# TensorE's attention program written out for all 64 tiles, in a cross-attention and mixture-of-experts kernel

## The chip, the core and the metric

The kernel runs on one core of one Trainium2 chip. The metric is the device time of one execution in microseconds (us). The engines are named as in the profile: PE is TensorE (PEld its weight loads), DVE is VectorE, ACT is ScalarE, POOL is GpSimd, SP is SyncE. A letter q behind an engine (DVEq, PEldq) is that engine's sequencer, which reads its instructions, computes registers, branches and waits on semaphores. Each engine has a program of its own, and the programs meet only in semaphores.

## What is computed

16 batches of 512 rows with 256 features attend to 1601 memory rows each, with only the 32 largest scores of a row kept; then follows a feed-forward layer with 16 experts, of which each row takes two, and a shared one.

```python
q = layernorm(x) @ Wq.T + bq;  k = ctx @ Wk.T + bk;  v = ctx @ Wv.T + bv
scores = einsum('btd,bsd->bts', q, k) / sqrt(256)        # 16 x 512 x 1601
vals, idx = top_k(scores, 32)                            # all others become -inf
x = x + softmax(masked scores) @ v @ Wo.T + bo
h = layernorm(x)
shared = silu(h @ Sg) * (h @ Su) @ Sd
probs = softmax(h @ Wr); two largest experts per row, weighted by their probabilities
x = x + shared + sum over the two of p * (silu(h @ Wg[e]) * (h @ Wu[e]) @ Wd[e])
```

All is in float32.

## The kernel before

The rows are cut into 64 tiles of 128, four to a batch (`TPB = 4`, `NT = 64`). The attention handles one tile per step. In step t (batch b, tile j of the batch, `par` the parity of the batch) the engines do, for different tiles at once:

- PE (its `step` at L1249) multiplies tile t's queries by the memory of its batch: 16 products into `scoreP`, in four chunks (L1258, recorded at L1180 in the helper `product`). For tile t-2 it turns the probabilities (L1264) and weighs the memory rows with them (L1270), for tile t-3 it projects the result (L1311, also L1180). In the last step of a batch (j = 3) it also makes the next batch's queries (`query`, L1235) and turns the next batch's memory (`turn_mem`, L1223). Product n of the first tile of a batch waits for these copies (L1257).
- ACT copies the scores from PSUM to `work` in two pieces (L730, L733), takes the exponentials (L767, L772) and copies every turned tile.
- DVE finds the 32 largest scores of a row in four rounds of MAX8 (L985 in the first round, L999 after it) and MATCH_REPLACE8 (L993, L1003), each over 1601 elements. Its first MAX8 of a tile waits for ACT's second copy (L980). Small operations for the residual, the layer norms and the routing lie between the rounds; L959 is the last of them in the last tile of a batch.
- POOL subtracts the rest from the probabilities (L568), makes row constants and scatters rows to the experts' lists.
- SP loads the memory of the batches, two batches ahead.

Every engine runs these steps through one helper, `walk` (L343), which is handed that engine's `step`. It writes out the first 16 tiles (`LEAD` = 2 pairs of batches), then has a hardware loop over pairs of batches (`Fori(2, 7)`: 5 passes of 8 steps, tiles 16 to 55), then writes out the tiles from 56 on and 8 more steps in which the pipeline runs empty. The five passes have four taken branches back, behind tiles 23, 31, 39 and 47. Within the loop, t and b are registers: semaphore values are computed by register instructions. The loop's own register instructions and its branch are recorded at L350. `turn` counts the uses of the two `turnP` buffers; `walk` sets its base anew in each pass (`turn.at`).

After the attention come the plan of the expert tiles, 144 expert tiles through `ewalk` (L361: 24 steps written out, a loop of 5 passes of 24 steps at L365, 6 steps more), and the shared expert with the final sum through `swalk` (L371, its loop at L375).

Of the kernel before, what the change touches and what calls it, by code (L numbers as in the profile page):

```python
# [18 lines left out]
TPB = 4  # L19
# [30 lines left out]
def xattn_moe_kernel(nc, x, ctx_1024, Wq, bq, Wk, bk, Wv, bv, Wo, bo, Wr, Wg, Wu, Wd, Sg, Su, Sd, out):  # L50
    B, T, D = x.shape
    S = ctx_1024.shape[1]
    E, _, F = Wg.shape
    FS = Sg.shape[1]
    DC = D // P
    FC = FS // P
    NT = B * T // P
# [45 lines left out]
    with ExitStack() as ctx:  # L103
# [239 lines left out]
        def walk(eng, step, turn=None):  # L343
            for t in range(LEAD * PAIR):
                step(t, t // TPB, t % TPB, t // TPB % 2)
            if turn:

                first, per = turn.n, 2 * BATCH_TURNS
                odd = first % 2
            with eng.Fori(LEAD, NP - 1) as p:  # L350
                if turn:
                    turn.at(p * per + (first - odd - LEAD * per), odd)
                for j in range(PAIR):
                    step(p * PAIR + j, p * 2 + j // TPB, j % TPB, j // TPB)
                assert turn is None or turn.n == per + odd
            if turn:
                turn.at((NP - 1 - LEAD) * per + first - odd, odd)
            for t in range(NT - PAIR, NT + 2 * TPB):
                step(t, t // TPB, t % TPB, t // TPB % 2)
# [808 lines left out]
        def _(pe):  # L1168
# [35 lines left out]
            turn = Count()  # L1204
# [142 lines left out]
                    pe.wait_ge(s_cum, 5 * B - 4 + TPB)  # L1347
                    product(scoreP[:, 0:E], [(ones[:], cum[:, TPB, :])]).then_inc(s_count, 1)

            walk(pe, step, turn)  # L1350

            pe.wait_ge(s_turnread, turn.now())

# [132 lines left out]
```

## Time and profile before

| | |
|---|---|
| time, median of 3 runs | 1634.15 us (1632.89 to 1635.14) |
| the profiled execution's time | 1635.94 us |
| its span, first to last instruction | 1634.2 us |
| mean granted clock of TensorE | 0.963 |
| attention, first scores to the last tile's | 34 to 1093 us |
| expert tiles and shared expert | some 1160 us to the end |
| PE busy | 1510.5 us, 92% of the span |
| DVE busy | 1308.0 us, 80% |
| ACT busy | 843.7 us, 52% |
| POOL busy | 715.3 us, 44% |

The page counts as busy only work on data; register, branch and semaphore instructions are not in it. The ends of matmuls are modelled, so neighbouring ones overlap in a list of times. The releaser of an idle stretch is inferred from semaphore events; "issue" means that the engine waited for nothing that the profile shows. A row with `x2` and more in a timeline is several instructions merged, and its second number is their time together.

### The profile page before, as it was taken

To read this page: it belongs to the slowest core of one execution; us is meant where nothing else is said; L and a number is where in the kernel's file an instruction comes from. 1 tells how busy PE (TensorE), PEld (TensorE's weight loads), DVE (VectorE), ACT (ScalarE), POOL (GpSimd) and SP (SyncE) were. 2 spreads that over 40 slices of the span, in tenths; PEclk is the share of its full clock that TensorE was granted. 3 is DMA by queue.
4 is the path that set the end of the run, shared out by engine and by line. 5 is a ranking of instruction groups with operands and counts; after the bars stand their busy time and mean duration, and the time that the engine had idled before them with its cause. 6 is when DMAs were issued, how large, how long until landed. Compare 5 with 4: busy or idle time off the path is not lost.

```text
span 1634.2 us, 30760 instructions
## 1 busy us (share of the span) xinstructions
PE 1510.5 (92%) x8549; PEld 1170.3 (72%) x8550; DVE 1308.0 (80%) x2247; ACT 843.7 (52%) x1609; POOL 715.3 (44%) x930
## 2 busy tenths in 40 slices
PE   6789999999899899989989999996399999989997
PEld 4567878778687677767868778776377777755664
DVE  0999999999899989989989999994444444458877
ACT  3446666666566656556656666653154555522211
POOL 3334354655446545555554655545400000037775
PEclk9899999999999999999999999997599999999999
DMA  5001102012020120201202012022554444424444
GB/s 165 1 1 54 50 13 72 27 54 80 15 67 27 55 80 14 67 25 56 80 15 67 27 54 67 14 65 88 178 158 139 147 151 141 129 81 142 144 133 147
DMA packets 111593, 126.19 MB, mean 77 GB/s; under 512 B 10295, under 2 KB 103278, under 8 KB 111470
## 3 DMA queue, kind: packets, MB, share of 16 engines
q1 hardware_dynamic: 77230, 71.08, 14.3%
q0 software_dynamic: 12352, 33.59, 6.6%
q10 hardware_dynamic: 21888, 19.93, 3.6%
q8 instruction: 71, 1.16, 0.3%
q14 instruction: 52, 0.43, 0.1%
HBM read 78.42 MB, written 46.14 MB: 76 GB/s over the span
## 4 chain that ended last, share of the span: by engine, by line
PE 48%; issue 27%; DVE 20%; ACT 2%; POOL 2%; DVEq 1%; DMA 1%; SPq 0%; ACTq 0%; POOLq 0%
PE scoreP L1180 23%; DVE work L1003 6%; PE pvP L1270 6%; PE outP L1180 4%; PE pvP L1180 4%; DVE work L993 4%; DVE best L985 3%; PE turnP L1180 3%; DVE best L999 3%; PE turnP L1223 2%; PE turnP L1396 2%; POOL expert_in L559 1%; PE turnP L1264 1%; PE scoreP L1409 1%; PE turnP L1425 1%
## 5 line engine op out<-in xcount | busy, mean ns | idle before, releaser
L1270 PE MATMUL pvP<-probT,mem 128*128 128x128 f32 (+1 forms) x3328 | 427.0, 276 | 0.0
L1270 PEld LDWEIGHTS pvP<-probT,mem 128*128 128x128 f32 (+1 forms) x3328 | 405.1, 193 | 3.8 <-ACT probT L756 0.2
L1180 PE MATMUL scoreP<-memT,qT 128*128 128x512 f32 (+1 forms) x1024 | 363.9, 508 | 15.6 <-issue 13.9
L999 DVE MAX8 best<-work 128x8 f32<-128x1601 f32 x192 | 349.7, 1821 | 11.2 <-DVE work L993 3.0
L1003 DVE MATCH_REPLACE8 work<-best,work 128x1601 f32<-128x1601 f32 x192 | 347.6, 1811 | 0.4 <-issue 0.4
L568 POOL TENSOR_TENSOR work<-work 128x1024 f32<-128x1024 f32 (+1 forms) x128 | 220.2, 1741 | 215.7 <-ACT work L772 214.1
L1180 PEld LDWEIGHTS scoreP<-memT,qT 128*128 128x128 f32 x1024 | 191.3, 192 | 166.1 <-issue 142.5
L642 POOL DMA_INDIRECT work<-expert_out,gidx x128 | 126.3, 987 | 330.6 <-issue 311.1
L756 ACT ACTIVATE probT<-turnP 128x512 f32<-128x512 f32 (+1 forms) x256 | 124.8, 514 | 126.8 <-PE turnP L1264 126.7
L985 DVE MAX8 best<-work 128x8 f32<-128x1601 f32 x64 | 116.2, 1816 | 52.4 <-ACT work L733 52.4
L1079 DVE SCALAR_TENSOR_TENSOR xnT<-xnT,scoreP 128x128 f32<-128x128 f32 x144 | 41.4, 287 | 142.8 <-ACT xnT L822 142.8
L559 POOL DMA_INDIRECT expert_in<-xn,slot_i x128 | 129.2, 1009 | 45.4 <-issue 32.0
L730 ACT ACTIVATE work<-scoreP,rowc 128x1024 f32<-128x1024 f32 x64 | 71.3, 1114 | 149.7 <-PE scoreP L1180 139.3
L1264 PE MATMUL turnP<-ident,work 128*128 128x128 f32 (+1 forms) x832 | 125.4, 278 | 17.6 <-POOL work L568 17.6
L1264 PEld LDWEIGHTS turnP<-ident,work 128*128 128x128 f32 (+1 forms) x832 | 101.0, 144 | 28.5 <-POOL work L568 18.9
L767 ACT ACTIVATE work<-work,negmax 128x1601 f32<-128x1601 f32 x64 | 103.8, 1621 | 27.6 <-DVE work L1003 27.6
L993 DVE MATCH_REPLACE8 work<-best,work 128x1601 f32<-128x1601 f32 x64 | 115.9, 1811 | 0.0
L1180 PE MATMUL scoreP<-mem,Sgu_sb 128*128 128x512 f32 x256 | 112.8, 593 | 0.8 <-ACT mem L852 0.8
L772 ACT ACTIVATE work<-work,negmax 128x1601 f32<-128x1601 f32 x64 | 103.7, 1620 | 0.0
L1180 PE MATMUL scoreP<-work,qT 128*128 x288 | 89.5, 393 | 8.1 <-issue 6.1
L822 ACT ACTIVATE xnT<-scoreP 128x128 f32<-128x128 f32 x144 | 39.9, 277 | 94.0 <-PE scoreP L1180 94.0
L1180 PE MATMUL scoreP<-mem,qT 128*128 x288 | 88.4, 390 | 0.0
(167 smaller groups left out, 2205.9 us busy)
## 6 DMA issues: line engine op xcount, KB each, us to landing
mem<-in_ctx_dram SPq DMA_DIRECT2D x16, 1536.0 KB
mem<-expert_in SPq DMA_DIRECT2D x144, 128.0 KB, 2.0
expert_out<-work ACTq DMA_DIRECT2D x144, 128.0 KB, 1.7
res<-in_x_dram SPq DMA_DIRECT2D x16, 512.0 KB, 7.0
out_dram<-res SPq DMA_DIRECT2D x15, 512.0 KB, 3.3
expert_in<-xn,slot_i POOLq DMA_INDIRECT x128, 2.4
memT<-in_L_ffn_Wd_dram SPq DMA_DIRECT2D x2, 1024.0 KB, 8.3
work<-expert_out,gidx POOLq DMA_INDIRECT x128, 2.8
```

The source lines that it names most:

```text
L559: nc.gpsimd.indirect_dma_start(out=expert_in[:, :], out_offset=bass.IndirectOffsetOnAxis(ap=slot_i[:, q, n, k:k + 1], axis=0), in_=xn2[:, ...
L568: nc.gpsimd.tensor_tensor(prob[:, a:z], prob[:, a:z], rest[:, j % 2, a:z], ALU.subtract).then_inc(s_masked, 1)
L642: nc.gpsimd.indirect_dma_start(out=gath[:, h * TPB + r, k, :], out_offset=None, in_=expert_out[:, :], in_offset=bass.IndirectOffsetOnAxis( ...
L756: nc.scalar.activation(probT[0:r, g[0]:g[-1] + 1, :], src[0:r, 0:len(g) * P].rearrange("p (c n) -> p c n", n=P), ACT.Copy).then_inc(s_turn ...
L767: nc.scalar.activation(rest[:, q, :], rest[:, q, :], ACT.Exp, bias=negmax[:, q:q + 1]).then_inc(s_exp, 1)
L985: nc.vector.max(best[:, q, 0:8], score[:, q, :]).then_inc(s_topk, 1)
L993: nc.vector.match_replace(rest[:, q, :], best[:, q, 0:8], score[:, q, :], GONE).then_inc(s_topk, 1)
L999: nc.vector.max(b8, rest[:, q, :]).then_inc(s_topk, 1)
L1003: nc.vector.match_replace(rest[:, q, :], b8, rest[:, q, :], GONE).then_inc(s_topk, 1)
L1180: mm = pe.matmul(to, lhsT, rhs, start=(n == 0), stop=(n == len(terms) - 1))
L1264: mm = pe.transpose(to[0:rows(c), n * P:(n + 1) * P], prob[:, c * P:c * P + rows(c)], ident[:])
L1270: mm = pe.matmul(pvP[:, h * P:(h + 1) * P], mem[0:rows(c), mq, c, h * P:(h + 1) * P], probT[0:rows(c), c, :], start=(c == 0), stop=(c == S ...
```

## The change

TensorE's call of `walk` is replaced by a plain Python loop over all 64 tiles and the 8 steps behind them. Its step function is the same, and it is called with the same tiles in the same order; t, b and all semaphore values are now constants, and `turn` counts on without being set. DVE, ACT and POOL still call `walk`, and SP's loop stays as it is, so they have the loop over pairs of batches as before.

```diff
                     pe.wait_ge(s_cum, 5 * B - 4 + TPB)
                     product(scoreP[:, 0:E], [(ones[:], cum[:, TPB, :])]).then_inc(s_count, 1)
 
-            walk(pe, step, turn)
+
+            for t in range(NT + 2 * TPB):
+                step(t, t // TPB, t % TPB, t // TPB % 2)
 
             pe.wait_ge(s_turnread, turn.now())
```

## Rows read from the trace of the kernel before

**Rows 1.** The page: busy time by engine, and the granted clock in 40 slices.
```profile
PE 1510.5 (92%) x8549; PEld 1170.3 (72%) x8550; DVE 1308.0 (80%) x2247; ACT 843.7 (52%) x1609; POOL 715.3 (44%) x930
PEclk9899999999999999999999999997599999999999
```

**Rows 2.** Stretches: from:to, length, busy PE, PEld, DVE, ACT, POOL, clock, DMA.
```profile
173.52:239.32 65.80, 64.96 (x413) 52.34 (x412) 64.72 (x93) 41.68 (x71) 28.36 (x40) 1.00 0.11 34
305.12:370.68 65.56, 64.64 (x412) 52.10 (x411) 64.59 (x94) 41.54 (x71) 36.44 (x49) 1.00 0.15 50
370.68:436.60 65.92, 61.64 (x389) 49.49 (x388) 64.58 (x93) 39.25 (x67) 36.42 (x49) 0.96 0.16 50
433.39:442.47 9.08, 9.08 (x26) 5.16 (x27) 3.23 (x5) 2.09 (x3) 3.77 (x5) 0.73 0.13 46
```

**Rows 3.** Waits from 298 to 978 us: total, times, longest; DVE's, then PE's.
```profile
DVE best L985 <- ACT work L733: 21.5, 4, 5.8
...
PE scoreP L1180 <- issue: 13.9, 4, 3.6
```

**Rows 4.** Timeline of PE behind tiles 23 and 55: start, length, instruction.
```profile
429.62 0.44 PE L1270 MATMUL pvP<-probT,mem 65*128 65x128 f32 x2
433.39 8.07 PE L1180 MATMUL scoreP<-memT,qT 128*128 128x512 f32 x16 [3.33 <-issue]
...
977.31 0.44 PE L1270 MATMUL pvP<-probT,mem 65*128 65x128 f32 x2
977.59 5.57 PE L1180 MATMUL scoreP<-memT,qT 128*128 128x512 f32 x16
```

**Rows 5.** Timeline of DVE behind tiles 23, 47 and 55.
```profile
436.41 0.28 DVE L959 TENSOR_REDUCE slot<-onehot 128x128 f32 x1
442.47 1.83 DVE L985 MAX8 best<-work 128x8 f32<-128x1601 f32 x1 [5.79 <-ACT work L733]
...
847.34 0.28 DVE L959 TENSOR_REDUCE slot<-onehot 128x128 f32 x1
852.83 1.83 DVE L985 MAX8 best<-work 128x8 f32<-128x1601 f32 x1 [5.22 <-ACT work L733]
...
984.10 0.28 DVE L959 TENSOR_REDUCE slot<-onehot 128x128 f32 x1
984.30 1.82 DVE L985 MAX8 best<-work 128x8 f32<-128x1601 f32 x1
```

**Rows 6.** PE's branches of L350: duration ns shortest/median/longest, first and last start us.
```profile
L350 PEldq COMPARE_BRANCH  x5: 83/3638/3816, 429.6 to 977.3; - x5
```

**Rows 7.** DMA queues from 161 to 298, then 434 to 571 us: packets, MB, share.
```profile
q8 instruction: 7, 0.11, 0.3%
...
q8 instruction: 8, 0.13, 0.4%
q14 instruction: 5, 0.04, 0.1%
```

**Rows 8.** DVE's sequencer at L350 behind tiles 23 and 47, and at L983.
```profile
L350 DVEq COMPARE_BRANCH  x1: 63/63/63, 435.0 to 435.0; - x1
L350 DVEq FUSED_REGOPS  x1: 81/81/81, 437.9 to 437.9; - x1
...
L350 DVEq COMPARE_BRANCH  x1: 63/63/63, 845.9 to 845.9; - x1
L350 DVEq FUSED_REGOPS  x1: 74/74/74, 848.6 to 848.6; - x1
...
L983 DVEq ALU_OP  x1: 40/40/40, 442.3 to 442.3; - x1
```

**Rows 9.** The expert loop: PE's branches; one pass; the only instruction queue from 1256 to 1434.
```profile
L365 PEldq COMPARE_BRANCH  x5: 76/207/242, 1256.7 to 1434.1; - x5
...
1257.00:1301.00 44.00, 41.73 (x216) 33.10 (x215) 18.71 (x72) 22.47 (x72) 0.00 (x0) 0.96 0.46 143
...
q14 instruction: 1, 0.01, 0.0%
```

## The prediction, made before the changed kernel had run

> **What bounds the kernel now.** The change touches one engine's program in the attention, tiles 16 to 55. So I read first the shares of the page, then the stretches of four tiles, then the waits inside the loop, and last both timelines at the seams of the loop.
>
> The page shows two engines near their limit, PE at 92% and DVE at 80% of the span [rows 1]. That is an average over stages. In the attention alone, in a stretch of four tiles (one batch) without a branch, DVE is busy 64.6 of 65.6 us and PE 64.6 [rows 2]. Both look full, so the share of busy time can't say who leads. The waits can: from 298 to 978 us, some 680 us, DVE waits for another engine on only one edge, its first MAX8 of a tile for ACT's second copy of the scores, 21.5 us in 4 times; PE has in the same time 13.9 us of "issue" in 4 times ahead of its score products [rows 3]. Four is the number of taken branches back, and both timelines put the stalls there. Behind tile 23 PE ends its last product at 430.06 us (429.62 + 0.44) and begins the next scores at 433.39; behind tile 55, where the loop is left and no branch is taken, the same two stand 977.31 + 0.44 and 977.59, with no pause [rows 4]. DVE pauses 5.79 us and 5.22 us behind tiles 23 and 47 and not at all behind tile 55, where MAX8 starts 0.20 us after L959 started [rows 5]. So outside the seams DVE sets the pace of the attention: written out, 65.80 us per batch, in the loop 65.56 and 65.92 [rows 2]. At a seam PE is late, and DVE stands.
>
> **The change, part by part.** *PE's four taken branches go.* Where the loop is left DVE's step from L959 to MAX8 is 0.20 us; at the seams it is 6.06 (442.47 - 436.41) behind tile 23 and 5.49 behind tile 47 [rows 5]. DVE's idle time at the four is 21.5 us [rows 3]; with the 0.08 us by which MAX8 begins before L959's end in the smooth case, four times, what PE's seams cost is 21.8 us. The slow products are in this already.
>
> *What is late next at the same place.* DVE keeps its loop, and its own branch. It is read at 435.0 us, while the engine still has work until 436.69 (436.41 + 0.28), and DVE's next instruction, the loop's register step, starts at 437.9; behind tile 47 the two are 845.9 and 848.6 [rows 5, 8]. So DVE's own branch costs 2.9 and 2.7 us, now hidden under the wait for PE. What is behind it: two more register or semaphore steps, which I put at 0.2 us from durations of 0.04 to 0.08 us each, then L983 at 442.3 and MAX8 at 442.47, 0.2 us more [rows 5, 8]. MAX8 could then start at 438.3 behind tile 23, 1.9 us after L959, and at 849.0 behind tile 47, 1.7 us after. The two seams between have 10.5 us of idle time together (21.5 - 5.79 - 5.22), much like the last, and I give them 1.9 each. The sum of what DVE's branch leaves is 1.9 + 1.9 + 1.9 + 1.7 = 7.4 us against 0.8 in the smooth case. PE's scores are ready before that: the smooth case lets MAX8 start 6.71 us after PE's first product (984.30 - 977.59), and behind tile 23 that product would start at 429.9 and MAX8 could at 436.6.
>
> Net: 21.8 + 0.8 - 7.4 = 15.2 us.
>
> The Trainium skill's Runtime: NRT & Kernel Launch, section Instruction fetch mechanics, says that fetching runs ahead only in sequence, and that a taken branch whose target isn't held stalls until it has been fetched. By that rule DVE's branch stalls as well, and the trace agrees with its 2.9 us. The same section puts PE's instruction memory at 2048 instructions; by this a body of 801 matmuls, 799 loads (the two stretches from 305.12 to 436.60 [rows 2]) and its register steps would just be held and the branch would fetch nothing. The 8 blocks per pass speak against that.
>
> *PE's register instructions in the loop go.* The stretch of four tiles is 65.80 us written out and 65.56 or 65.92 in the loop, with DVE equally busy. PE's pace isn't what shows there, so I take 0; at the ends, 0.2 us per batch over ten batches either way, 2 us.
>
> *Code of 40 steps is fetched once, in place of a body five times.* By the two stretches of 137 us this is 7 blocks per 8 tiles in place of 8 [rows 7], and in the written-out stretch PE's clock is 1.00 and it is busy 64.96 of 65.80 us [rows 2]. Cost 0; the cover is the fetch in advance. If a block came late, I bound it by a taken branch's stall, 3.3 us, and its slow products; below nothing I see no way for it.
>
> *Semaphore values, counts and the order of work* are the same. At the first tile of a batch there is little slack: DVE starts 1.01 us after PE's last score product when it waits for it (442.47 - 433.39 - 8.07), and 1.14 us behind tile 55, so PE is 0.13 us ahead [rows 4, 5]. DVE's pause of 1.7 to 1.9 us adds to that, in PE's favour.
>
> *All behind the attention* is shifted earlier and otherwise equal. Sum: 1635.94 - 15.2 = 1620.7 us for the profiled execution. That one is 1.8 us over the median of 1634.15, so against the median it is 1618.95, and I forecast 1619.0, 0.93% less.
>
> **The rivals.** *A. DVE's branch costs nothing more* (its fetch comes earlier when PE's fetches don't precede it, or my two hidden waits overlap otherwise): the whole 21.8 us come back, 1612.4 us. For it: the stall of DVE's branch is nowhere in the list of waits. Against it: the register step at 437.9 is after the branch by more than DVE's remaining work, in both seams shown [rows 8].
>
> *B. The pause isn't the branch's* but belongs to each pair of batches, say a wait for a copy or for POOL; then it stays, and the time is 1634. For it: the view calls the cause only "issue", and the four pauses are where a pair of batches ends too. Against it: the written-out tiles and the exit behind tile 55 have the same data dependences and no pause [rows 4, 5]. That the diff would not do what it says comes to the same time, and isn't to be expected: nothing on PE is looped there any more.
>
> *C. Written-out code is fetched too late in some blocks.* There are some 28 blocks behind the lead (7 per 8 tiles). At 3.3 us and 2.5 us of slow products each, two or three late blocks eat the gain of 15.2 us; with one, 1624.8. Against it: none is late in the written-out stretch from 173.52 to 239.32, with PE idle for 0.84 us in all [rows 2].
>
> *D. Slower: the expert loop loses its fetched body.* The layout of PE's code behind the attention shifts by some 32 steps. Now the loop at L365 branches in 0.21 us, and q8 brings not one block from 1256 to 1434 us [rows 9]: its body (216 matmuls, 215 loads and register steps) is held. If its new place made it reach over one block too many, its four taken branches would each cost what those of L350 do, 3.3 to 3.6 us and 2.5 us of slow products, in all about 24 us: 1619 + 24 = 1643 us. It decides from where the body no longer fits; its body is less than a third as long as the attention's, which doesn't, so that I hold this for unlikely.
>
> **How the numbers follow.** The forecast (DVE's own branch is what is late next) gets 0.77, A 0.12, B 0.03, C 0.04 (half of it still faster), D 0.03, and 0.01 for slower by something else. The forecast's own bounds are 2 us for the register instructions and 0.3 us per seam for the steps that I estimated, about 1.2 us: 1616 to 1622. To hold 8 in 10 with A partly in and with one late block of C, the range is 1612 to 1624. A measurement of this kernel can tell 0.2%, 3.3 us, from no change. Faster by more than that: 0.77 + 0.12 + 0.03 = 0.92; within it: 0.03 + 0.01 = 0.04; slower: 0.03 + 0.01 = 0.04.
>
> **What would show it.** Right: PE's "issue" stalls of 3.3 to 3.6 us are gone, the scores behind tiles 23, 31, 39 and 47 last 5.6 us with the clock at 1.00, and DVE's MAX8 follows L959 by 1.7 to 1.9 us there, put down to issue and no longer to L733; the register step at L350 still stands 2.7 to 2.9 us behind DVE's branch. PE's scores are then ready over a microsecond before DVE reads them. A is shown by MAX8 0.2 us behind L959. B by the pause still standing on PE, C by "issue" stalls of PE away from the seams, D by branches at L365 of over 3 us and q8 blocks between 1240 and 1420 us. It would also be wrong if the four-tile stretches between seams changed from 65.6 to 65.9 us: then PE, not DVE, would have set the pace.

## The result and the profile after

The changed kernel took 1613.99 us, median of four runs (1613.3 to 1617.87), against 1634.64 us of the kernel before: a ratio of 0.988, 95% interval 0.986 to 0.990. A second comparison on another occasion gave 1618.25 against 1631.96 us, 0.9905 (0.989 to 0.992). The forecast of 1619.0 us lies above both medians, by 5.0 and 0.8 us, and its range of 1612 to 1624 holds both.

The list of waits from 297 to 961 us, DVE's and then PE's (total, times, longest), answers to [rows 3]:

```profile
DVE best L985 <- issue: 5.7, 4, 1.5
DVE best L999 <- issue: 1.8, 5, 0.4
...
PE turnP L1223 <- ACT qT L690: 7.8, 10, 0.8
PE turnP L1180 <- issue: 4.7, 4, 1.3
```

DVE's 21.5 us of waiting for ACT's copy of late scores have become 5.7 us in which it waits for nothing that the profile shows, in the same four places. PE has no stall ahead of the scores any more. In their place stands one of 1.1 to 1.3 us, four times, ahead of a product at L1341. The list calls it issue; in the code PE waits there for counts that come from DVE and POOL (L1339, L1340), so PE seems to run ahead and to wait for the later side.

PE's timeline behind tile 23 (start, length, instruction) answers to [rows 4]:

```profile
428.45 0.44 PE L1270 MATMUL pvP<-probT,mem 65*128 65x128 f32 x2
428.72 5.55 PE L1180 MATMUL scoreP<-memT,qT 128*128 128x512 f32 x16
```

No pause, and 5.55 us for the 16 score products where they took 8.07. DVE's timeline behind tiles 23 and 47 answers to [rows 5]:

```profile
435.24 0.28 DVE L959 TENSOR_REDUCE slot<-onehot 128x128 f32 x1
436.89 1.83 DVE L985 MAX8 best<-work 128x8 f32<-128x1601 f32 x1 [1.38 <-issue]
...
834.15 0.27 DVE L959 TENSOR_REDUCE slot<-onehot 128x128 f32 x1
835.91 1.83 DVE L985 MAX8 best<-work 128x8 f32<-128x1601 f32 x1 [1.48 <-issue]
```

And its sequencer at L350 behind tile 47 (duration ns, then start us), to [rows 8]:

```profile
L350 DVEq COMPARE_BRANCH  x1: 63/63/63, 832.7 to 832.7; - x1
L350 DVEq FUSED_REGOPS  x1: 74/74/74, 835.6 to 835.6; - x1
```

MAX8 follows L959 by 1.65 and 1.76 us; before it was 6.06 and 5.49. The register step is 2.9 us behind DVE's branch (2.7 before), and MAX8 0.3 us behind the step. Below, the length of a seam is the time from the first MAX8 of the last tile of a pass to that of the next tile: 16.2 us where nothing stalls, 22.1, 21.6, 21.4 and 21.5 us in the kernel before, 17.6, 17.8, 17.6 and 17.8 us in the kernel after. Busy time and clock in stretches of the kernel after (from:to, length, busy PE, PEld, DVE, ACT, POOL, clock) answer to [rows 2]; the last is from PE's first score product behind tile 23 to DVE's MAX8:

```profile
172.36:238.17 65.81, 64.97 (x412) 52.35 (x412) 64.73 (x94) 41.72 (x71) 28.39 (x40) 1.00 0.11 34
303.97:369.52 65.55, 64.60 (x412) 52.05 (x411) 64.58 (x94) 41.54 (x70) 36.51 (x49) 1.00 0.16 50
428.74:436.91 8.17, 8.17 (x40) 5.65 (x39) 6.73 (x11) 5.32 (x10) 3.23 (x4) 1.00 0.00 1
```

The pace between the seams is what it was, 65.81 and 65.55 us per batch, and the clock at the seam is 1.00.

Where the gain lies is read from the first MAX8 of the first and of the last tile. The view of L985 gives count, duration, and first and last start; the kernel before, then after:

```profile
L985 DVE MAX8 best<-work x64: 1806/1818/1829, 40.7 to 1098.8; 128x8 f32<-128x1601 f32 x64
```

```profile
L985 DVE MAX8 best<-work x64: 1807/1818/1829, 40.4 to 1081.9; 128x8 f32<-128x1601 f32 x64
```

That is 1058.1 and 1041.5 us: 16.6 us of the 22.3 by which this pair of spans differs (1634.2 and 1611.9). Of these 16.6 us the four seams give 15.8, and 0.8 lie in the first batch, which took 67.2 us before and 66.4 after. The other 5.7 us lie outside. In the first batch and outside, TensorE does the same in both kernels; the first experiment shows how far these parts move by themselves.

### The profile page after: what moved, and what is told of

Same layout as the page of the kernel before. It is cut to its first block, busy times and chain, and to the rows that moved or that the text cites. A ratio compares the mean times of both kernels' runs of the same rounds, so it can differ in the third digit from the quotient of the medians.

```text
span 1611.9 us, 30329 instructions
## 1 busy us (share of the span) xinstructions
PE 1495.8 (93%) x8549; PEld 1161.2 (72%) x8550; DVE 1308.2 (81%) x2247; ACT 844.8 (52%) x1609; POOL 716.3 (44%) x930
## 3 DMA queue, kind: packets, MB, share of 16 engines
q1 hardware_dynamic: 77230, 71.08, 14.6%
## 4 chain that ended last, share of the span: by engine, by line
PE 41%; issue 31%; DVE 22%; ACT 2%; POOL 2%; DVEq 1%; DMA 1%; SPq 0%; ACTq 0%; POOLq 0%
PE scoreP L1180 20%; DVE work L1003 6%; DVE work L993 5%; PE outP L1180 4%; PE pvP L1180 4%; DVE best L985 4%; PE pvP L1270 4%; DVE best L999 3%; PE turnP L1180 2%; PE turnP L1398 2%; PE turnP L1223 2%; POOL expert_in L559 1%; PE scoreP L1411 1%; PE turnP L1427 1%; PE turnP L1264 1%
## 5 line engine op out<-in xcount | busy, mean ns | idle before, releaser
L1180 PE MATMUL scoreP<-memT,qT 128*128 128x512 f32 (+1 forms) x1024 | 356.0, 500 | 1.7 <-ACT work L733 1.7
L1079 DVE SCALAR_TENSOR_TENSOR xnT<-xnT,scoreP 128x128 f32<-128x128 f32 x144 | 41.4, 288 | 141.7 <-ACT xnT L822 141.7
L985 DVE MAX8 best<-work 128x8 f32<-128x1601 f32 x64 | 116.2, 1816 | 35.2 <-ACT work L733 29.5
```

The lines of the kernel that those rows point to most:

```text
L985: nc.vector.max(best[:, q, 0:8], score[:, q, :]).then_inc(s_topk, 1)
L1180: mm = pe.matmul(to, lhsT, rhs, start=(n == 0), stop=(n == len(terms) - 1))
```

## The experiments

The letters of theories and rivals in an expectation are its own; where a rival of the prediction is meant, the text says so.

### What doesn't come from the change

Both kernels were run again for a second profile, with no edit.

> The changed kernel once more, for its spread and a second profile. In the first pair of profiles the seams of the loop gave back 15.8 us of the span's 22.3; 1.15 us lay ahead of the loop and 5.4 us behind the last scores. Theory N (these 6.5 us are differences of TensorE's clock from one execution to the next, which the change doesn't make): from the first tile's first MAX8 to the last tile's it takes 1041.5 us again, within 0.3, while the rest of the span moves by 1 to 3 us against the first profile; the median difference from the kernel before is 16 to 20 us. Theory C (they come with the change): the rest of the span is the same again within 0.5 us, and the median difference is 22 us.

> The kernel before once more, with a second profile. Theory N: 1058.05 us again from the first tile's first MAX8 to the last tile's, within 0.3, and the rest of the span (576.1 us in the first profile) shorter by 1 to 4 us. Theory C: the rest of the span is 576 us again, within 0.5 us. The time is that of the kernel before by either.

The kernel after took 1618.25 us (1612.48 to 1618.9), the kernel before 1632.16 us (1628.28 to 1636.23). The rows of L985, before again and after again:

```profile
L985 DVE MAX8 best<-work x64: 1807/1818/1829, 41.9 to 1097.8; 128x8 f32<-128x1601 f32 x64
```

```profile
L985 DVE MAX8 best<-work x64: 1806/1818/1829, 45.7 to 1086.9; 128x8 f32<-128x1601 f32 x64
```

After: 1041.2 us, the same within 0.3. Before: 1055.9, some 2.1 us shorter than in the first profile. Two seams, where PE's stall or its slow products were shorter (7.34 us for the products behind tile 23, not 8.07), make 1.3 us of it; the first batch makes the other 0.8, with 66.4 us in place of 67.2. The rest of the span was 576.1 and 574.4 us in the two profiles of the kernel before, 570.4 and 575.9 in the two of the kernel after. So theory N is right that the part outside moves between executions of one kernel, but by up to 5.5 us and not 1 to 3, and the median difference, 13.7 us, came out under its 16 to 20. For the kernel before, 0.3 us was too narrow as well.

Almost all of the 5.5 us lies at the start: the first MAX8 begins at 40.4 and at 45.7 us. Behind the last tile's first MAX8 the two profiles of the kernel after agree (530.0 and 530.2 us), and both are shorter than those of the kernel before (535.4 and 532.5), which by itself would speak for theory C. The first and last start of L1079, one of DVE's steps in each of the 144 expert tiles, tell more; in this order before, before again, after, after again and the run exp56 of below, whose attention is the changed kernel's:

```profile
L1079 DVE SCALAR_TENSOR_TENSOR xnT<-xnT,scoreP x144: 286/287/290, 1179.1 to 1439.4; 128x128 f32<-128x128 f32 x144
...
L1079 DVE SCALAR_TENSOR_TENSOR xnT<-xnT,scoreP x144: 286/288/290, 1178.5 to 1435.6; 128x128 f32<-128x128 f32 x144
...
L1079 DVE SCALAR_TENSOR_TENSOR xnT<-xnT,scoreP x144: 286/288/290, 1159.8 to 1417.2; 128x128 f32<-128x128 f32 x144
...
L1079 DVE SCALAR_TENSOR_TENSOR xnT<-xnT,scoreP x144: 286/288/291, 1164.8 to 1422.4; 128x128 f32<-128x128 f32 x144
...
L1079 DVE SCALAR_TENSOR_TENSOR xnT<-xnT,scoreP x144: 286/288/290, 1167.4 to 1423.0; 128x128 f32<-128x128 f32 x144
```

The expert tiles took 260.3 us in the first profile of the kernel before and 257.1 in its second, about the 257.4 and 257.6 of the kernel after: that part is a difference between executions. From the last tile's first MAX8 to the first expert tile it is 80.3 and 80.7 us before and 77.9 twice after, but 80.9 in exp56 (1167.4 - 1086.5), so this step too comes without the change. That it never comes with it, two profiles of each kernel can't show.

The start differs in PE's timeline, here in the first and second profile of the kernel after:

```profile
14.56 1.97 PE L1180 MATMUL turnP<-work 128*128 128x256 f32 x8
16.37 1.89 PE L1180 MATMUL outP<-work 128*128 128x256 f32 x8
```

```profile
16.09 3.76 PE L1180 MATMUL turnP<-work 128*128 128x256 f32 x8
19.64 3.09 PE L1180 MATMUL outP<-work 128*128 128x256 f32 x8
```

The same eight products take 1.97 us in one and 3.76 in the other. The first record of TensorE's granted clock, which is one of the full clock (2.4 GHz), begins 13.4 us into the one profile and 22.1 us into the other; ahead of it the trace says nothing of the clock. What can be laid to the change is at most the difference of the first figures, 14.4 us (1055.9 - 1041.5) to 16.9 us (1058.1 - 1041.2); at the four seams alone it is 14.5 to 15.9 us.

### Whose pace it is, and what is left at the seams

DVE's attention program was written out as well; in the second run DVE's alone, with TensorE's loop kept.

```diff
-            walk(dve, step)
+            for t in range(NT + 2 * TPB):
+                step(t, t // TPB, t % TPB, t // TPB % 2)
```

> The changed kernel with VectorE's attention program written out as well; ScalarE and GpSimd keep their loops. Theory (VectorE sets the pace between the seams, and what is left at the four seams, 17.6 to 17.8 us where 16.2 is smooth, is the fetch behind its own branch): 6.0 us less than the changed kernel, 1608 us, and at most 1.8 us more less for the stalls of 0.4 us inside its loop; each seam takes 16.2 to 16.3 us. Rival P (TensorE sets the pace, and VectorE's pause only uses up slack): 0 to 1 us less, 1613 to 1614 us.

> VectorE's program written out, TensorE's loop kept (the kernel before otherwise). Theory (the two branches' fetches lie beside each other, and TensorE's is the longer): no gain at the seams, still 21.4 to 22.1 us each, and 0 to 2 us less in all, 1632 to 1634.6 us. Rival S (the two stalls add up in series): 6 us less, 1628 us, and seams of 20 us.

With both written out: 1614.52 us (1610.76 to 1616.04), and 1038.4 us from first to last tile, 3.0 less than the changed kernel. A fall of 6.0, to 1608 us, was expected, and neither forecast was met whole. The seams did nearly what the theory says, 16.6, 16.3, 16.3 and 16.3 us where they had been 17.6 to 17.8, so DVE's branch was what was left and TensorE didn't hold DVE back: rival P falls there. But away from the seams DVE became slower, 65.8 to 66.2 us per batch where its loop takes 65.6. DVE's waits in this run show small new stalls, for nothing that is in the profile:

```profile
DVE work L1003 <- issue: 0.5, 2, 0.3
DVE negmax L992 <- issue: 0.4, 1, 0.4
```

Set beside the changed kernel's, DVE's start times slip in steps of 0.2 to 0.4 us. Written-out code costs DVE some of what the branch cost.

DVE's alone: 1634.9 us, ratio 1.0024 (1.0012 to 1.0036), so slightly slower, and 0.3 us over the range that was expected. Its waits:

```profile
DVE best L985 <- ACT work L733: 19.2, 4, 5.1
```

The seams are 21.1 to 21.5 us. In the two profiles of the kernel before they were 21.4 to 22.1 and 21.1 to 21.6; 20 us, as rival S has it, is none of them. The two branches' delays lie side by side, and PE's is the longer; rival S falls. This is why taking PE's away brings some 4 us a seam and not what PE loses there: DVE's own is uncovered.

### The number of branches against the length of the body

TensorE's loop with bodies of 16 steps, two passes, the rest written out.

```diff
-            walk(pe, step, turn)
+            ...
+            with pe.Fori(0, 2) as p:
+                turn.at(p * per + (first - odd), odd)
+                for j in range(2 * PAIR):
+                    step(p * (2 * PAIR) + (LEAD * PAIR + j), p * 4 + (2 * LEAD + j // TPB), j % TPB, j // TPB % 2)
+            ...
```

> TensorE's loop with bodies of 16 steps (2 passes, tiles 16 to 47), the rest written out: one taken branch in place of four. Theory F (each taken branch to code that isn't held costs once): one pause of 3.3 to 3.6 us on TensorE and a slow block of scores behind tile 31, that seam 21.1 to 22.1 us, the three others 17.6 to 17.8; 1044.9 to 1045.8 us from the first MAX8 to the last tile's. Rival L (the price grows with the length of the body): a pause near 7 us, 1049 us. Rival B of the prediction (the pause belongs to each pair of batches): four pauses, 1056 to 1058 us.

PE's one stall, in its timeline, and DVE's waits:

```profile
565.15 7.34 PE L1180 MATMUL scoreP<-memT,qT 128*128 128x512 f32 x16 [3.28 <-issue]
```

```profile
DVE best L985 <- ACT work L733: 5.0, 1, 5.0
DVE best L985 <- issue: 4.1, 3, 1.4
```

One branch, one stall of 3.28 us and one slow block of scores; 21.3 us for that seam and 17.6 to 17.7 for the others; 1044.9 us in all. Theory F is met to 0.1 us. The body is twice as long and the price the same, so rival L falls, and so does rival B of the prediction: the three pairs of batches without a branch have no pause. The kernel ran once (1617.07 us), and the reading rests on the seams, not on that time.

### Where a body is held

TensorE's expert loop, which branches in 0.2 us, got bodies of 48 and of 56 tiles; tiles that no longer fill a pass are written out (`last` is the last step of a pass, here 47 or 55).

```diff
-                if r < BODY - 1:
+                if r < last[0]:
...
-            ewalk(pe, estep)
+            ...
+            with pe.Fori(0, 2) as p:
+                for r in range(48):
+                    estep(p * 48 + (BODY + r), r)
+            ...
```

> The changed kernel with TensorE's expert loop in bodies of 48 steps (2 passes, the rest written out), some 1470 instructions by twice the 736 recorded in a pass of 24; one taken branch. Theory F: the body is shorter than the attention's of some 1770, which isn't held; if it is held the branch takes 0.2 us as before and the queue brings nothing in its second pass. If it isn't, the branch takes 3.3 to 3.8 us. Rival (the length doesn't matter, what follows the branch does): 0.2 us here and in the run with 56.

> As the run with 48, with bodies of 56 steps, some 1720 instructions, about as long as the attention's body of some 1770. Theory F: its one taken branch takes 3.3 to 3.8 us, and TensorE's queue brings the body again in the second pass (7 blocks). Rival (the length doesn't matter): 0.2 us and no blocks.

PE's branches of the loop with 48, one taken and one that falls through, then with 56:

```profile
L1417 PEldq COMPARE_BRANCH  x2: 76/157/238, 1277.3 to 1361.0; - x2
```

```profile
L1417 PEldq COMPARE_BRANCH  x2: 79/2224/4369, 1299.0 to 1403.0; - x2
```

And the queue of TensorE's instructions in the second pass with 56 (1299 to 1403 us); with 48 (1277 to 1361 us) it has no row at all:

```profile
q8 instruction: 9, 0.15, 0.7%
```

0.24 us with 48 and 4.37 us with 56. So it is the length of the body that decides, in another stage and with other code: some 1470 instructions are held over a taken branch, some 1720 are not (estimates, from the 736 recorded in a pass of 24). Theory F is met in what it says of the two bodies; its price of 3.3 to 3.8 us and its 7 blocks were too low for the 4.37 us and 9 blocks. Each of the two kernels ran once. The changed kernel's expert loop has the old 24, and its branches took 0.215 us at the median: rival D of the prediction didn't come about, and this shift of the code by itself didn't bring it. The page Runtime: NRT & Kernel Launch of the Trainium skill, section Instruction fetch mechanics, puts PE's instruction memory at 2048 instructions. The measurement decides: a body of some 1720, under that number, is fetched again.

The run with 48 took 1603.67 us, and nothing that I had in mind made it so short. Its attention took the usual 1041.7, and behind the last tile's first MAX8 it took 520.3 us, where the changed kernel has 530.0 and 530.2. Its expert stage shows where, in stretches without and with a pass end:

```profile
1237.00:1278.00 41.00, 41.00 (x217) 31.54 (x215) 18.61 (x72) 22.86 (x72) 0.00 (x0) 1.00 0.50 154
1278.00:1321.30 43.30, 40.99 (x218) 32.06 (x218) 18.73 (x72) 22.70 (x72) 0.00 (x0) 1.00 0.47 145
```

### Holding DVE's body

DVE's step needs no parity, so its loop can run over one batch and half the body.

```diff
-            walk(dve, step)
+            for t in range(LEAD * PAIR):
+                step(t, t // TPB, t % TPB, 0)
+            with dve.Fori(2 * LEAD, B - 2) as b:
+                for j in range(TPB):
+                    step(b * TPB + j, b, j, 0)
+            for t in range(NT - PAIR, NT + 2 * TPB):
+                step(t, t // TPB, t % TPB, 0)
```

> The changed kernel with VectorE's loop over one batch per pass (4 steps, 10 passes) in place of a pair (8 steps, 5 passes); its step needs no parity. Its body is then half as long. Theory F (VectorE's pause at the seams and its stall of 0.36 us inside the loop are fetches of code that its memory doesn't hold): its instruction queue brings next to nothing in the loop, each seam takes 16.2 us, and from the first tile's first MAX8 to the last tile's it takes 1041.4 - 5.8 - 1.8 = 1033.8 us, against 1038.4 with VectorE written out; 1606 to 1610 us in all. Rival B (the pause is the price of a taken branch of VectorE, whatever the body's length): ten seams of 17.7 us, and 1047 us. Rival P (TensorE then sets the pace): between, 1036 us.

```profile
L985 DVE MAX8 best<-work x64: 1807/1818/1829, 39.5 to 1073.1; 128x8 f32<-128x1601 f32 x64
...
L1011 DVEq COMPARE_BRANCH  x10: 50/56/67, 367.0 to 957.0; - x10
```

1033.6 us where 1033.8 were expected, with ten passes and nine taken branches; each seam takes 16.2 us. Behind tile 23 DVE's timeline reads

```profile
434.02 0.28 DVE L959 TENSOR_REDUCE slot<-onehot 128x128 f32 x1
434.22 1.82 DVE L985 MAX8 best<-work 128x8 f32<-128x1601 f32 x1
```

In all it took 1610.31 us (1607.75 to 1615.05), 0.988 (0.986 to 0.990) of the kernel before, at the upper end of what was expected. The 7.6 us that its attention gains on the changed kernel show in the profile; in whole times they are hardly larger than the spread of the rest.

### A faster kernel, and the other engines' loops

> The changed kernel with VectorE's attention loop over one batch per pass, and with TensorE's expert loop written out for all 144 tiles as well. In the changed kernel 24 expert tiles take 44 us with TensorE's clock at 0.96 to 1.00; in the run with bodies of 48 they take 40.4 to 41.0 us where no pass of TensorE ends, and 43.3 us where one does, though the branch takes only 0.2 us. Theory E (what a pass end costs there is the load of an expert's number that only begins behind the branch, and products that are slower after that pause; without pass ends all 24-tile stretches take 40.4 to 41.0 us): the span is 1033.6 us for the attention as with the short loop and 556 to 560 us for the rest, 1593 to 1597 us in all. Rival N (the 10 us less in the run with 48 were a difference between executions): 570 to 576 us for the rest and 1606 to 1612 us in all. Rival Q (written-out expert code is fetched late): stalls of issue on TensorE at each 16 KB, over 1612 us.

> All four engines' attention programs written out. Theory F: ScalarE's and GpSimd's bodies are held (no late instruction was seen behind their branches, 0.3 us), so their loops cost nothing: within 0.7 us of the 1038.4 us from the first tile's first MAX8 to the last tile's that VectorE and TensorE written out gave. Rival (their branches take part in the seams): 1 us or more less. Rival Q (more code is streamed through one queue, and fetches come later): 1 us or more longer.

The first has DVE's short loop, and TensorE's expert loop written out:

```diff
-                if r < BODY - 1:
+                if i + 1 < MT + 6:
                     know(i + 1, r + 1, 2)
...
-            ewalk(pe, estep)
+            for i in range(MT + 6):
+                estep(i, i)
```

It took 1584.39 us (1582.59 to 1588.78), 0.971 (0.970 to 0.973) of the kernel before: clearly faster than both kernels. The rest of the span fell from 570 to 576 us to 553.4. That is more than theory E asked for (556 to 560 us, and 1593 to 1597 in all): away from the ends 24 tiles take 39.1 us (by DVE's first step of each tile), not 40.4. In the changed kernel PE's timeline at a pass end is

```profile
1236.99 0.27 PE L1411 MATMUL scoreP<-ident,xnT 128*128 128x128 f32 x1
1238.79 0.69 PE L1180 MATMUL scoreP<-work,qT 128*128 x2 [1.53 <-issue]
1239.32 0.59 PE L1180 MATMUL scoreP<-mem,qT 128*128 x2
1240.65 0.41 PE L1398 MATMUL turnP<-ident,mem 128*128 128x128 f32 x2 [0.74 <-issue]
```

and these stalls, 2.3 us together behind a branch of 0.2, are gone; rivals N and Q fall. That they are the load of an expert's number is read from the code (`know` loads it right behind the branch) and wasn't tried apart. The further 1.3 us per 24 tiles may be PE's register instructions for the loop's counts; that is argued, not shown.

With all four attention programs written out, one run of 1613.71 us: 1038.5 us from first to last tile, the 1038.4 of TensorE and DVE alone. ScalarE's and GpSimd's loops cost nothing, as theory F has it.

## Why the prediction was right, and where it missed

*What bounds the kernel.* Right. DVE sets the pace between the seams; shown by the unchanged 65.55 and 65.81 us per batch, and by the short loop, in which DVE alone was changed and the attention fell by all of DVE's stalls.

*PE's four branches.* Right. The stalls and the slow score blocks are gone, and the run with one branch brings exactly one back. The cause is shown too: the body isn't held, since a body of about that length isn't held in the expert loop either and a shorter one is.

*What is late next.* Right, and slightly mis-sized. DVE's own branch leaves 1.65, 1.82, 1.60 and 1.76 us from L959 to MAX8 in place of my 1.9, 1.9, 1.9 and 1.7: together 6.8 us in place of 7.4. The terms that were off are the two hidden steps behind the register step, 0.3 us and not 0.4 in all at a seam, and the two middle seams, which I had set like the first. So the seams gave 15.8 us (21.5 - 5.7) in the forecast's own pair and not 15.2. Rival A, the whole 21.8 us, would have given 1612.4, and the first median of 1614 is nearer to it than to my 1619; yet A is refuted by DVE's timeline. A total can lie near a rival whose mechanism isn't there.

*All behind the attention is otherwise equal.* This is the step that missed. I held the rest of the span equal between two executions and the seams of the kernel before constant. The rest moved by 5.5 us between two executions of one kernel, and the seams of the kernel before by 1.3 us. In the first pair of profiles the spans differ by 22.3 us: 15.8 at the seams, 0.8 in the first batch, 0.3 at the start and 5.4 behind the last scores. In the second pair it is 13.2 us: 14.6 at the seams and 2.3 behind, less 3.8 at the start. The forecast term for the seams was near in both, while the term put at nothing moved the total by several us. That the medians, with gains of 20.6 and 13.7 us, differ for the same reason is likely from this and not shown run by run.

*PE's register instructions, code fetched once, slack.* Zero, zero, and more slack, as put: PE's scores behind tile 23 end at 434.27 us, and DVE reads them after 436.89. What I hadn't named is where PE gives this lead back, the 1.1 to 1.3 us at the product of L1341. It costs nothing. Rivals C and D didn't come about; DVE, not PE, is the engine on which written-out code showed small stalls. In the chances there is a slip: half of C's 0.04 was said to be still faster, and the sum for faster takes 0.03 of it.

## What to carry to other kernels

Look at the first instruction behind each taken branch of every engine, not at the branch that is on the path alone: the delays lie side by side, and removing the longest pays only down to the next. Where a loop's body is held its branch costs little, and a shorter body can then beat writing it out, as on DVE here (1033.6 against 1038.4 us). What only begins behind the branch can cost all the same, as the 2.3 us per pass of TensorE's expert loop show. Where the body was too long, a branch took over 3 us on PE, and nearly 3 passed on DVE's sequencer. Before a total is read as for or against a theory, profile the old kernel twice: what differs between two executions of one kernel is the limit for what a total can tell.

## What the runs showed of the hardware that I had not expected

- TensorE's code: a body of some 1470 instructions is held over a taken branch (0.24 us), one of some 1720 isn't (4.37 us), and in the attention the price doesn't grow when the body doubles (3.3 to 3.8 us of branch with 8 steps, 3.47 with 16).
- DVE's written-out code ran slower than its loop by up to 0.6 us per 66 us, in steps of 0.2 to 0.4 us.
- In the expert stage a pass end with a branch of 0.2 us cost TensorE 2.3 us, and writing the stage out brought some 20 us, more than the change studied here.
- The same eight products at the start took 1.97 us in one execution and 3.76 in another of the same kernel, whose first record of the full clock came 8.7 us later.
